# Half of the square matrices' loads issued by GpSimd, in pieces of 256 KB

**Profile.** How to read it: one execution, slowest core, us unless ns; L and a number is a source line. 1 busy time by engine, 2 the same in 40 slices (tenths; PEclk the granted TensorE clock), 3 DMA queues, 4 the chain that set the end, 5 groups by cost and what they waited for, 6 DMA issues and landing times.

```text
span 1003.3 us, 13599 instructions
## 1 busy us (share of the span) xinstructions
PE 934.0 (93%) x4858; PEld 699.3 (70%) x4858; DVE 863.2 (86%) x875; ACT 646.7 (64%) x707; POOL 145.7 (15%) x103
## 2 busy tenths in 40 slices
PE   0999997999999999999999899999999999999985
PEld 0999853677767776777776677766776677677753
DVE  4586956589989999899889988999898999898974
ACT  0021254578687778777877687778777887787740
POOL 1440000001400140042003200310040014001400
PEclk9899997899999999999999999999999999999977
DMA  9999995399999999989998999899989998999700
GB/s 201 249 254 255 262 380 181 122 336 331 339 362 377 329 339 378 371 309 363 380 367 276 341 378 365 297 357 372 373 294 364 370 360 310 370 371 365 239 1 16
DMA packets 165535, 308.57 MB, mean 308 GB/s; under 512 B 6595, under 2 KB 76659, under 8 KB 165508
## 3 DMA queue, kind: packets, MB, share of 16 engines
q1 hardware_dynamic: 165508, 308.22, 90.8%
HBM read 307.80 MB, written 0.39 MB: 307 GB/s over the span
## 4 chain that ended last, share of the span: by engine, by line
PE 32%; DVE 26%; DMA 18%; issue 12%; ACT 8%; SPq 4%; DVEq 0%; ACTq 0%
DVE w_lo L956 20%; PE bank L1301 18%; DMA ring<-in_L_ffn_W_dram 12%; PE bank L1171 6%; ACT w_hi L645 5%; DMA ring<-in_L_ffn_Wg_dram 5%; SPq L460 3%; PE bank L1178 3%; DVE arena L1035 1%; PE bank L1337 1%; DVE hid L1017 1%; DVE h_lo L1030 1%; PE bank L1437 1%; ACT silu L680 1%; DVE w_lo L1075 0%
## 5 line engine op out<-in xcount | busy, mean ns | idle before, releaser
L956 DVE TENSOR_TENSOR w_lo<-ring,w_hi 128x2048 fp32r<-128x2048 f32 (+3 forms) x288 | 612.2, 2161 | 53.9 <-ACT w_hi L645 53.4
L645 ACT CAST w_hi<-ring 128x2048 fp32r<-128x2048 f32 (+3 forms) x288 | 497.0, 1742 | 125.6 <-DMA ring<-in_L_ffn_Wg_dram 57.3
L1301 PE MATMUL bank<-w_hi,x_hi 128*96 128x512 f32 (+2 forms) x784 | 293.3, 374 | 8.5 <-DVE w_lo L956 6.8
L1301 PE MATMUL bank<-w_lo,x_hi 128*96 128x512 f32 (+2 forms) x784 | 291.9, 372 | 0.0
L1301 PE MATMUL bank<-w_hi,x_lo 128*96 128x512 f32 (+2 forms) x784 | 291.0, 371 | 0.0
L1301 PEld LDWEIGHTS bank<-w_hi,x_hi 128*96 128x96 f32 x784 | 127.5, 163 | 55.4 <-DVE w_lo L956 10.4
L1301 PEld LDWEIGHTS bank<-w_hi,x_lo 128*96 128x96 f32 x784 | 127.7, 163 | 40.0
L1301 PEld LDWEIGHTS bank<-w_lo,x_hi 128*96 128x96 f32 x784 | 127.5, 163 | 39.5 <-issue 0.5
L1301 PE MATMUL bank<-w_hi,h_hi 128*96 128x512 f32 (+1 forms) x352 | 142.2, 404 | 11.5 <-DVE w_lo L956 10.8
L1301 PE MATMUL bank<-w_lo,h_hi 128*96 128x512 f32 (+1 forms) x352 | 138.6, 394 | 0.0
L1301 PE MATMUL bank<-w_hi,h_lo 128*96 128x512 f32 (+1 forms) x352 | 138.0, 392 | 0.0
(11 more groups left out here) (183 smaller groups left out, 687.2 us busy)
## 6 DMA issues: line engine op xcount, KB each, us to landing
ring<-in_L_ffn_W_dram SPq DMA_DIRECT2D x64, 2048.0 KB, 9.5
ring<-in_L_ffn_Wg_dram SPq DMA_DIRECT2D x32, 2048.0 KB, 9.5
ring<-in_L_ffn_W_dram SPq DMA_DIRECT2D x16, 1536.0 KB, 8.1
ring<-in_L_ffn_Wg_dram SPq DMA_DIRECT2D x8, 1536.0 KB, 9.1
ring<-in_L_ffn_Wg_dram SPq DMA_DIRECT2D x8, 1216.0 KB, 7.2
ring<-in_L_ffn_W_dram SPq DMA_DIRECT2D x8, 1216.0 KB, 6.9
ring<-in_L_ffn_W_dram SPq DMA_DIRECT2D x8, 1024.0 KB, 6.8
ring<-in_L_gnn_wq_dram SPq DMA_DIRECT2D x32, 128.0 KB, 4.7
```

Of the source, the lines that this page charges most:

```text
L645: nc.scalar.copy(hi, raw).then_inc(s_hi, 1)
L956: nc.vector.tensor_tensor(lo, raw, hi.bitcast(F32), ALU.subtract).then_inc(s_lo, 1)
L1301: last = nc.tensor.matmul(b, x_parts[xp], w_parts[wp], start=(start and i == 0), stop=(stop and i == 2))
```

**Timings so far.**

| | before |
|---|---|
| time, median of 2 (lowest to highest) | 1007.11 us (1006.89 to 1007.32) |
| the profiled execution: time, span | 1005.03 us, 1003.3 us |
| busy over the span | PE 934.0, DVE 863.2, ACT 646.7, POOL 145.7 us |
| DMA, mean | 308 GB/s |
| first 160 us: a load of a square matrix, to landing | 3.4 to 5.2 us a piece (median) |
| 0 to 12 us, 12 to 25 us | 207, 194 GB/s |
| 25 to 120 us | 246 to 259 GB/s |

**Computes.**

```python
x = x + _L0_gnn_ref(_layernorm(x), edge_index, edge_type, etw, wq, bq, wk, bk, wv, bv, wiq, ..., wo, bo)
x = x + _L0_ffn_ref(_layernorm(x)[None], centroid, Wg, bg, W1, b1, W2, b2)[0]   # 8 experts, 2736 wide
x = x + _L1_gnn_ref(_layernorm(x), edge_index, W, b)
x = x + _L1_ffn_ref(_layernorm(x)[None], rhs)[0]

# in _L0_gnn_ref: N = 96, E = 3072, 16 heads of 64, all matrices 1024x1024 float32
q = x @ wq.T + bq; k = x @ wk.T + bk; v = x @ wv.T + bv
q2 = q @ wiq.T + biq; k2 = k @ wik.T + bik; v2 = v @ wiv.T + biv      # split into heads
mask = _build_mask(edge_index, edge_type, edge_type_weights)            # last edge of a pair wins
attn = softmax(q2 @ k2.T * scale + mask)
out = (attn @ v2) @ wo.T + bo
```

**Change tried.** SyncE issues quadrants 0 and 2 of a half, GpSimd quadrants 3 and 1, in pieces of 8 blocks (256 KB). GpSimd issues the first five halves ahead of its comparisons, the sixth, seventh and eighth after comparison pairs 0, 7 and 15, and the rest behind them. Each slot has a second semaphore for GpSimd's pieces, and VectorE waits for both. Two memsets of bias rows, which the small loads wait for, move behind GpSimd's constants.

```diff
-    PIECE = 4
+    PIECE = 8
+    SP_QUADRANTS, POOL_QUADRANTS = (0, 2), (3, 1)
...
+        s_other = [sem(f"s_other{s}") for s in range(HSLOTS)]
...
-            return 1 if LOAD_ORDER[i // 2] == LO else Q * (HALF // B // PIECE)
+            return 1 if LOAD_ORDER[i // 2] == LO else len(SP_QUADRANTS) * (HALF // B // PIECE)
...
+        def pieces(i, quadrants):
+            m, hf, s, nb = LOAD_ORDER[i // 2], i % 2, i % HSLOTS, HALF // B
+            w = SQUARES[m].rearrange("(o b) (q i) -> q b o i", b=B, q=Q)
+            dst = ring[:, s, :].rearrange("p (o i) -> p o i", i=QF)
+            return [(dst[B * q:B * (q + 1), o:o + PIECE, :], w[q, :, hf * nb + o:hf * nb + o + PIECE, :])
+                    for o in range(0, nb, PIECE) for q in quadrants]
...
-                for o in range(0, nb, PIECE):
-                    for q in (0, 2, 1, 3):
-                        sp.dma_start(dst[B * q:B * (q + 1), o:o + PIECE, :],
-                                     w[q, :, hf * nb + o:hf * nb + o + PIECE, :]).then_inc(s_full[s], 16)
+                for to, rows in pieces(i, SP_QUADRANTS):
+                    sp.dma_start(to, rows).then_inc(s_full[s], 16)
...
-            nc.gpsimd.memset(bg_rows, 0.0).then_inc(s_rows0, 1)
-            nc.gpsimd.memset(b1_rows, 0.0).then_inc(s_rows0, 1)
...
+            nc.gpsimd.memset(bg_rows, 0.0).then_inc(s_rows0, 1)
+            nc.gpsimd.memset(b1_rows, 0.0).then_inc(s_rows0, 1)
+
+            def load_half(i):
+                s = i % HSLOTS
+                if i >= HSLOTS:
+                    pool.wait_ge(s_wt, i - HSLOTS + 1)
+                for to, rows in pieces(i, POOL_QUADRANTS):
+                    nc.gpsimd.dma_start(to, rows).then_inc(s_other[s], 16)
+
+            for i in range(HSLOTS + 1):
+                load_half(i)
             pool.wait_ge(s_const, 6)
             wait_taken(pool, ("edges", 0))
             for c in range(EC):
                 nc.gpsimd.tensor_scalar(src1h[:, c, :], iota_n, eT[:, 0, c:c + 1], None, ALU.is_equal)
                 last = nc.gpsimd.tensor_scalar(dst1h[:, c, :], iota_n, eT[:, 1, c:c + 1], None, ALU.is_equal)
+                if c in (0, 7, 15):
+                    load_half(HSLOTS + 1 + c // 7)
             last.then_inc(s_1h, 1)
+            for i in range(2 * HSLOTS, 2 * len(SQUARES) - 2):
+                load_half(i)
...
                 dve.wait_ge(s_full[s], half_loaded(i))
+                dve.wait_ge(s_other[s], half_loaded(i))
```

More of the change, by code:

```diff
@@ L453, in _ @@
                     continue
-                w = SQUARES[m].rearrange("(o b) (q i) -> q b o i", b=B, q=Q)
-                dst = ring[:, s, :].rearrange("p (o i) -> p o i", i=QF)
-                nb = HALF // B
-                for o in range(0, nb, PIECE):
-                    for q in (0, 2, 1, 3):
-                        sp.dma_start(dst[B * q:B * (q + 1), o:o + PIECE, :],
-                                     w[q, :, hf * nb + o:hf * nb + o + PIECE, :]).then_inc(s_full[s], 16)
+                for to, rows in pieces(i, SP_QUADRANTS):
+                    sp.dma_start(to, rows).then_inc(s_full[s], 16)
             def load_up_like(e, g, slot, src):
```

**After the run.** Run time went up by 1.8%.

The changed kernel takes 1028.67 us (1025.86 to 1031.48) where the one before took 1007.11: 1.0175 times the time, interval 1.0112 to 1.0239. The profiled execution took 1031.48 us, span 1029.8.

What follows compares the result with a forecast made beforehand. It took DMA loads to bound the head until 43 us and TensorE the chain after 52 us. Head gain and TensorE stall summed to 1007.1 - 2.5 + 4 = 1008.6; it predicted 1008 us, 1000.5 to 1014 in 8 of 10 cases.

Steps and rivals of the forecast that it cites:

- Larger pieces keep their runs of 1 KB: Loading of the square matrices, first 160 us: DMA keeps its 242 to 245 GB/s, and faster issue by itself gives nothing.
- After 52 us the chain runs on TensorE, so DMA has nothing more to give.: Stretch after 52 us: TensorE sets the time there, so no gain from DMA; what is added lies on GpSimd.
- the hole in DMA's work: At 20 to 25 us, where small loads are issued, DMA falls below 243 GB/s, missing 2.6 us; GpSimd's pieces should fill it.
- the head ends 2.5 us earlier: Stretch until 43 us, where VectorE waits for the fourth half's last piece: filling DMA's gap saves about 2.5 us.
- At 1 us each the twelve issues between the comparisons stall TensorE by 4 us.: GpSimd's 48 comparisons, 38.43 to 62.47 us: issues add 12 us, taken as likelier than 0.43 us each, adding 5.
- 8.0 us of slack before the edge count: GpSimd's comparisons end at 62.47 us, TensorE's edge count stands at 70.50; delays within 8.0 us cost nothing.
- The named way to a slower time: An issue of 256 runs takes GpSimd 2 us, comparisons end 24 us late, TensorE waits 16 us; chance of slower 0.03.

**Why the prediction was wrong.**

The forecast was 1008 us with 1000.5 to 1014; 1028.67 us were measured, 1.0175 times the time before (1.0112 to 1.0239).

**The main cause.** What the engines wait for landed later, at two places that cost nearly the same, so that mending one left the other.

In the profile of the changed kernel the wait that ended last was the one for the small loads (edge list, bias rows, centroids). Beside GpSimd's queue the centroids landed at 39.7 us instead of 24.4, and TensorE began its edge count 14.3 us late. It had stood idle for 2.8 us just before, and from there to 95 us its granted clock was 0.50 to 0.51 of full speed (1.2 GHz) where it had been 1.00: 4.9 us more.

Behind that, the halves of the square matrices (2 MB each, loaded one after the other) came late by about as much. With the small loads let through and no issue between GpSimd's comparisons, which the edge count needs, the kernel still took 1027.93 us, 1.0173 times the time before: the whole loss of the change. This has two reasons, each of which costs about 1% where the other is absent. First, pieces of 256 KB: with SyncE alone issuing them the kernel took 1020.45 us, 1.0099 times before, at 219 instead of 256 GB/s from 60 to 110 us. Second, GpSimd's queue: with two queues and pieces of 128 KB, the small loads let through and no issue between the comparisons, it took 1020.44 us, also 1.0099. There 24.93 MB had moved before VectorE had the tenth half, against 22.80 before. That the order of the loads is what costs the time in this second case is worked out from these bytes; no run kept two queues and put the order right.

**"Larger pieces keep their runs of 1 KB", so the rate stays.** This step failed. The runs stayed and the rate did not. With SyncE alone issuing pieces of 256 KB, a packet took 79 ns of an engine's time instead of 68 from 10 to 15 us (113.2% of 16 engines over 5 us for 1142 packets, against 112.5% for 1326). That run also exchanged the order of the last two quadrants. With two queues only the size differed between two runs, and 256 KB moved 227 GB/s where 128 KB moved 246: the size alone costs rate. Why a larger piece moves more slowly stays open.

**"After 52 us the chain runs on TensorE, so DMA has nothing more to give."** This step failed too. DMA had nothing to give, but much to take, and this was not asked. Before, TensorE began a half's product every 7.9 us (72.48 to 96.09 us for three): 2.10 MB in 7.9 us is 266 GB/s, within 4% of the 256 that DMA moved there, and VectorE already waited 2.24 us for the tenth half. A chain on one engine hid a second limit of the same height, with little room for a loss of rate or order.

**GpSimd's pieces, queued beside the small loads, fill the hole in DMA's work, and the head ends 2.5 us earlier.** This step failed. The hole was filled, by GpSimd's packets, and the small loads paid. From 20 to 25 us GpSimd's queue moved 1.10 MB and SyncE's 0.04; the centroids landed at 39.7 us instead of 24.4, TensorE's first product started 15.4 us late, and VectorE was done with the first four halves at 53.8 us instead of 47.9. The Trainium skill, in "DMA: Bandwidth & Descriptors", section "Queues, rings and completion order", has each DMA engine go round the queues by packets, a whole packet at a time. By that rule short loads beside large packets crawl. The trace agrees from 30 to 35 us, where each queue moved 301 packets, GpSimd's 0.98 MB and SyncE's 0.22. From 20 to 25 us SyncE's moved fewer than its turn, 179 packets against 336; why was not tried.

This wait stands in the changed kernel's chain, and still it is not the cause of the time by itself: with GpSimd held back until the small loads had landed, TensorE started at 29.3 us and the kernel took 1022.91 us (1.0138, 1.0063 to 1.0212, which overlaps the change's interval); with the issues between the comparisons gone too, 1027.93 us.

**At 1 us each the twelve issues between the comparisons stall TensorE by 4 us.** An issue took 0.58 us, 7 us in all. By the prediction's own rule, 8.0 us of slack before the edge count, that stalls nothing. TensorE waited 2.8 us all the same, because the slack had shrunk to 4.2: the comparisons started 15.3 us late, and TensorE was ready for the edge count only 11.5 us late. That this is near the forecast's 4 is luck. With the comparisons unbroken the kernel took 1023.42 us (1.0130, 1.0050 to 1.0209).

**The named way to a slower time** was an issue of 2 us and 1020 us. The time was slower still, for another reason, and an issue cost 0.58 us.

The Trainium skill says in the same page, section "Issuing engines are not separate DMA queues", that issuing from several engines saves only the issuer's time, as all share the same DMA engines. The runs agree that a second queue moves no more: 246 GB/s with two queues against 256 with one, in pieces of 128 KB.

**What to carry to other kernels.**

Before a load is given to a second queue, ask what the DMA engines will do first: two queues share them by packets, not by need, so that later halves and large packets can overtake what is waited for, as they did here. A chain on a compute engine does not mean that DMA has room; compare the bytes that the stage needs per step with what DMA moves in the same stretch. When one late start is put right and the time stays, look for the next limit of the same height, and compare the bytes moved by the time a wanted tile lands: in these runs the same bytes later was rate, and more bytes went with a changed order. And look at TensorE's granted clock behind a new wait: here 2.8 us of idle time were followed by 4.9 us of slower work.

**What the runs showed of the hardware that was not expected.**

- Pieces of 256 KB in one quadrant moved 219 GB/s where 128 KB moved 256, with the same runs of 1 KB (one queue, the order of two quadrants exchanged); with two queues and the same order, 227 against 246.
- GpSimd's packets held 3.3 KB, SyncE's one run of 1 KB or less; with both queues at work GpSimd's took 99.1% of the engines' time (20 to 25 us of the changed kernel).
- An issue on GpSimd took 0.58 us for 256 KB and 0.55 us for 128 KB (16 in 8.76 us): hardly more for twice the runs. SyncE's issue, 0.43 us as a rule, took up to 6.84 us beside GpSimd's queue.
